# Four state slots, the last block's sum directly behind its scan, and chunk steps written out instead of looped

## The diff under test

- `h` gets four slots (`HB`) instead of two; the scan's waits for a free slot look four states back instead of two.
- ScalarE's evacuations of blocks 0, 1, 2 stand behind the exponentials 1, 2, 3 instead of 0, 1, 2.
- VectorE sums the last block of state n-1 behind scan 3 of state n; before, it summed that of n-2 behind scan 0 of state n. `gate_first` moves from g = 5 to 6.
- TensorE turns block 0 back at b = 3, and blocks 1 and 2 at b = 0 and 1 of the next state; before, blocks 0 and 1 at b = 2 and 3, and block 2 at b = 0.
- `x2T` becomes another name for `hT`, with a wait of `hT_copy` on `lg_mm`.
- The loop over pairs of steps is gone: all 19 steps are written out.

```diff
 CT = CB * P
 NC = TOK // CT
 NG = 4
+HB = 4
 EPS = 1e-5
 E, TOPK, FF = 8, 4, 512
 KF = FF // P
...
 
         b_rows = sb("b_rows", [P, 2, NG, CT])
         dbu = sb("dbu", [P, 2, 2, CT])
-        h = sb("h", [P, 2, KJ, CT])
+        h = sb("h", [P, HB, KJ, CT])
         h_last = sb("h_last", [P, NS, KJ])
         hs = sb("hs", [P, SB, DI])
         y_last = sb("y_last", [P, 2, DI])
...
         n_nb = sb("n_nb", [P, CB])
         x1 = sb("x1", [P, CB, DM])
         xn = sb("xn", [P, CB, DM])
-        x2T = sb("x2T", [P, KD, CT])
+        x2T = hT
 
         p_y = ps("p_y", [P, KJ * SB * P])
         p_da = ps("p_da", [P, 2, CT])
...
 
         def steps(eng, body):
 
-            first, pairs = 6, (NC - 2 - 6) // 2
-
             def run_of(v):
                 return {"pre": v < NC, "front": 1 <= v < NC + 1, "main": 2 <= v < NC + 2, "back": 3 <= v}
 
-            for v in range(first):
-                body(Span(v, v, v), v % 2, run_of(v))
-            with eng.Fori(0, pairs) as i:
-                for v in (first, first + 1):
-                    body(Span(i * 2 + v, v, v + 2 * (pairs - 1)), v % 2, run_of(v))
-            for v in range(first + 2 * pairs, NC + 3):
+            for v in range(NC + 3):
                 body(Span(v, v, v), v % 2, run_of(v))
 
         def tokens_of(dram, c):
...
             def keep_last(c, n):
                 wait(eng, s["scan_done"], c, lambda i: NS * KJ * i + KJ * (n + 1))
                 alone(eng, s["pool_carrier"])
-                eng.tensor_tensor(h_last[:, n, :], h[:, n % 2, :, CT - 1],
+                eng.tensor_tensor(h_last[:, n, :], h[:, n % HB, :, CT - 1],
                                   keep_chunk[:, bass.ds(c.i, 1)].to_broadcast([P, KJ]), ALU.mult).then_inc(s["last_done"], 1)
 
             def keep_halo(c):
...
             def hT_copy(c, k):
                 wait(eng, s["xT_done"], c, lambda i: KD * i + k + 1)
                 wait(eng, s["z_mm"], c, lambda i: KJ * i)
+                wait(eng, s["lg_mm"], c, lambda i: i - 2)
                 eng.activation(hT[:, k, :], p_m[:, :], ACT.Identity,
                                bias=ln_gb[:, 1, k:k + 1], scale=ln_gb[:, 0, k:k + 1]).then_inc(s["hT_done"], 1)
 
...
                                 y_start(front, 1 - par)
                         if run["back"] and g in (59, 61):
                             x2_copy(back, (g - 59) // 2)
-                        if b < SB and n == 0:
+                        if b and n == 0:
                             if run["back"]:
-                                evacuate(back, 1 - par, NS - 1, b)
-                        elif b < SB and run["main"]:
-                            evacuate(main, par, n - 1, b)
+                                evacuate(back, 1 - par, NS - 1, b - 1)
+                        elif b and run["main"]:
+                            evacuate(main, par, n - 1, b - 1)
                         if run["back"]:
                             if g == 0:
                                 take_stat(back)
...
                     wait(eng, s["dbu_done"], c, lambda i: 2 * NS * i + 2 * n + j // 2 + 1)
                 if j == 0:
 
-                    wait(eng, s["fwd_done"], c, lambda i: NS * CB * i + CB * (n - 1))
+                    wait(eng, s["fwd_done"], c, lambda i: NS * CB * i + CB * (n - HB + 1))
                     wait(eng, s["last_done"], c, lambda i: NS * (i - 1) + n + 1)
 
-                    wait(eng, s["last_done"], c, lambda i: NS * i + n - 1)
-                eng.tensor_tensor_scan(h[:, n % 2, j, :], p_da[:, j % 2, :], dbu[:, j // 2, j % 2, :],
+                    wait(eng, s["last_done"], c, lambda i: NS * i + n - HB + 1)
+                eng.tensor_tensor_scan(h[:, n % HB, j, :], p_da[:, j % 2, :], dbu[:, j // 2, j % 2, :],
                                        h_last[:, n, j:j + 1], ALU.mult, ALU.add).then_inc(s["scan_done"], 1)
 
             def sum_last(c, par, n):
...
                         g = n * KJ + j
                         if run["main"]:
                             scan(main, n, j)
-                        if j == 0:
-                            if n <= 1:
+                        if j == CB - 1:
+                            if n == 0:
                                 if run["back"]:
-                                    sum_last(back, 1 - par, NS - 2 + n)
+                                    sum_last(back, 1 - par, NS - 1)
                             elif run["main"]:
-                                sum_last(main, par, n - 2)
+                                sum_last(main, par, n - 1)
                         if run["back"]:
-                            if g == 5:
+                            if g == 6:
                                 gate_first(back, 1 - par)
                             if g == 10:
                                 gate_last(back, 1 - par)
...
                 else:
                     wait(eng, s["evac_done"], c, lambda i: NS * SB * i + SB * n + max(b - 1, 0))
                 for j in range(KJ):
-                    mm = eng.transpose(p_ht[:, b % 2, j * P:(j + 1) * P], h[:, n % 2, j, b * P:(b + 1) * P], ident[:, :])
+                    mm = eng.transpose(p_ht[:, b % 2, j * P:(j + 1) * P], h[:, n % HB, j, b * P:(b + 1) * P], ident[:, :])
                 mm.then_inc(s["fwd_done"], 1)
 
             def add_back(c, n, b):
...
                         if n == 0:
                             if run["back"]:
                                 turn_states(back, NS - 1, b)
-                                if b == 0:
-                                    add_back(back, NS - 2, 2)
-                                if b >= 2:
-                                    add_back(back, NS - 1, b - 2)
+                                if b < 2:
+                                    add_back(back, NS - 2, b + 1)
+                                if b == 3:
+                                    add_back(back, NS - 1, 0)
                         elif run["main"]:
                             turn_states(main, n - 1, b)
-                        if g == 4 and run["back"]:
-                            add_back(back, NS - 1, 2)
+                        if g in (4, 5) and run["back"]:
+                            add_back(back, NS - 1, g - 3)
                         if run["main"]:
-                            if n > 1 and b == 0:
-                                add_back(main, n - 2, 2)
-                            if n and b >= 2:
-                                add_back(main, n - 1, b - 2)
+                            if n > 1 and b < 2:
+                                add_back(main, n - 2, b + 1)
+                            if n and b == 3:
+                                add_back(main, n - 1, 0)
                             if g in (8, 9, 12, 13):
                                 add_skip(main, (8, 9, 12, 13).index(g))
                         if run["front"]:
```

## The program it belongs to

```python
dA = jnp.exp(jnp.einsum('bld,dn->bldn', dt, A))          # 512 channels, 16 states
dBu = jnp.einsum('bld,bln->bldn', dt * u, Bm)
def step(hc, inp):
    dA_t, dBu_t, C_t = inp
    hc = dA_t * hc + dBu_t
    y_t = jnp.einsum('bdn,bn->bd', hc, C_t)
    return (hc, y_t)
...
y = jnp.transpose(ys, (1, 0, 2)) + u * D
y = y * jax.nn.silu(z)
out = jnp.einsum('bld,dm->blm', y, W_out)
```

## Baseline

| what | value |
|---|---|
| time, median of 3 | 4434.86 us (4431.17 to 4439.31) |
| profiled execution: time / span | 4430.39 / 4428.6 us |
| TensorE busy | 3273.6 us (74%) |
| VectorE busy | 2566.5 us (58%) |
| ScalarE busy | 2204.4 us (50%) |
| GpSimd busy | 2636.6 us (60%) |
| scan, VectorE, 1024 of them | 1295.2 us, 1278 ns each |
| turn of states, TensorE matmuls, 4096 | 714.8 us, 305 ns each |
| evacuation, ScalarE, 768 | 526.7 us, 686 ns each |
| exponential, ScalarE, 1024 | 699.8 us, 687 ns each |

### One profiled run, no edit

One profiled execution on the slowest core, in us unless ns is written; L12 is line 12 of the kernel. 1 busy time (PEld: TensorE's weight loads), 2 busy tenths in 40 slices (PEclk: granted clock), 3 DMA queues, 4 the chain that ended last, 5 costly groups with the idle time before them and its releaser, 6 DMA issues. The chain is left out here.

```text
span 4428.6 us, 60413 instructions
## 1 busy us (share of the span) xinstructions
PE 3273.6 (74%) x17500; PEld 2501.9 (56%) x17501; DVE 2566.5 (58%) x3079; ACT 2204.4 (50%) x3833; POOL 2636.6 (60%) x2089
## 2 busy tenths in 40 slices
PE   5888788878877877787876351019999999999930
PEld 1555555555655555555555230018888888888830
DVE  1677777766766767677767630005555555555534
ACT  3766666656666766676666210014444444444410
POOL 1566656656666656666667466756666666666620
PEclk8999889978988988898888655559999999999965
DMA  1111111111111111121111397556666666666644
GB/s 50 34 39 44 48 44 44 39 49 39 43 44 41 46 44 36 42 52 40 41 32 43 133 316 230 192 185 192 171 174 175 184 177 172 172 174 183 176 95 152
DMA packets 249891, 463.58 MB, mean 105 GB/s; under 512 B 16712, under 2 KB 196048, under 8 KB 239456
## 3 DMA queue, kind: packets, MB, share of 16 engines
q1 hardware_dynamic: 162720, 356.57, 25.5%
q0 software_dynamic: 53184, 71.08, 9.7%
q10 hardware_dynamic: 33792, 33.56, 2.6%
HBM read 335.02 MB, written 126.12 MB: 104 GB/s over the span
## 5 line engine op out<-in xcount | busy, mean ns | idle before, releaser
L666 DVE TENSOR_TENSOR_SCAN h<-p_da,h_last,dbu 128x512 f32<-128x512 f32 x1024 | 1295.2, 1278 | 663.6 <-ACT p_da L439 568.4
L333 POOL TENSOR_TENSOR dbu<-w,b_rows 128x1024 f32<-128x1024 f32 x512 | 1207.1, 2358 | 381.4 <-DVE h L666 381.0
L771 PEld LDWEIGHTS p_ht<-ident,h 128*128 128x128 f32 x4096 | 546.9, 157 | 836.9 <-issue 356.1
L771 PE MATMUL p_ht<-ident,h 128*128 128x128 f32 x4096 | 714.8, 305 | 381.5 <-DVE y_last L676 198.0
L446 ACT ACTIVATE hs<-p_ht,c_t 128x512 f32<-128x512 f32 x768 | 526.7, 686 | 613.0 <-PE p_ht L771 610.8
L439 ACT ACTIVATE p_da<-dt,a_neg 128x512 f32<-128x512 f32 x1024 | 699.8, 687 | 51.1 <-DVE h L666 28.0
L1565 POOL DMA_INDIRECT y_d<-res,tokens x284 | 443.1, 1560 | 367.1 <-ACT res L1477 205.7
L780 PE MATMUL p_y<-ident,hs 128*128 128x128 f32 x3072 | 508.9, 293 | 19.2 <-DVE yg L683 19.2
L1555 POOL TENSOR_TENSOR act_lo<-act,act_hi 128x512 fp32r<-128x512 f32 x284 | 404.4, 1528 | 129.2 <-ACT act_hi L1470 127.4
L1506 DVE TENSOR_SCALAR gate<-p_g,b_gu 128x512 f32<-128x512 f32 x284 | 211.8, 746 | 416.2 <-PE p_g L1397 416.0
L1397 PE MATMUL p_o<-dn,act_hi 128*128 x2272 | 419.0, 285 | 15.3 <-ACT res L1477 15.2
(11 more groups left out here) (205 smaller groups left out, 4998.5 us busy)
## 6 DMA issues: line engine op xcount, KB each, us to landing
gu<-gu_d SPq DMA_DIRECT2D x71, 2048.0 KB, 8.6
b_rows<-scan_b SPq DMA_DIRECT2D x64, 1024.0 KB, 8.7
x_rows<-xs_d SPq DMA_DIRECT2D x71, 516.0 KB, 8.5
rows<-xn_d ACTq DMA_DIRECT2D x64, 512.0 KB, 4.2
gu_d<-gu_cut SPq DMA_DIRECT2D x8, 2048.0 KB, 7.8
x_in<-in_x SPq DMA_DIRECT2D x16, 512.0 KB, 9.7
xb<-in_x SPq DMA_DIRECT2D x16, 512.0 KB, 9.6
x_d<-x SPq DMA_DIRECT2D x16, 512.0 KB, 2.9
```

What stands on the lines that cost most here:

```text
L333: eng.tensor_tensor(dbu[:, jp], w[:, par, 2 * jp:2 * jp + 2, :], b_rows[:, n // NG % 2, n % NG, :].unsqueeze(1).to_broadcast([P, 2, CT]), ...
L666: eng.tensor_tensor_scan(h[:, n % 2, j, :], p_da[:, j % 2, :], dbu[:, j // 2, j % 2, :], h_last[:, n, j:j + 1], ALU.mult, ALU.add).then_in ...
L771: mm = eng.transpose(p_ht[:, b % 2, j * P:(j + 1) * P], h[:, n % 2, j, b * P:(b + 1) * P], ident[:, :])
```

## On the chip

Faster: a run takes 2.3% less time than it did.

The changed kernel takes 4335.12 us (median of 4 runs, 4331.56 to 4339.92), beside 4437.09 us for the kernel before. The ratio is 0.977, with a 95% interval of 0.975 to 0.9789: it is 102 us faster, where 275 us were forecast.

What follows compares the result with a forecast made beforehand. The prediction took a cycle of waits between engines, with no engine full, to set the pace of 146.8 us a chunk. 4435 - 256 (order) - 20 (loop) = 4159, predicted as 4160 us, range 4030 to 4310.

Steps and rivals of the forecast that it cites:

- The forecast for the order: Sixteen chunk steps: 16 us a chunk off VectorE's wait, to about 131 us a chunk, 256 us in all.
- the 36 us per chunk that VectorE waits for ScalarE's exponentials: Chunk steps: part of a cycle of waits between engines said to set the pace; 16 us of it would go.
- TensorE's 115 us of work a chunk: Chunk steps: TensorE's work within 146.8 us, mostly what is left after the change; its sequence would not pack fully.
- three openings: Chunk cycle: exponential 1 freed from an evacuation, last block's sum before the next first scan, four slots freeing scans from turns.
- The bound from matmuls per stretch: Loop: 594 + 632 matmuls looped against 642 + 639 written out; 4.3% over eight chunks, at most 50 us, 20 counted.
- The feared stalls of 20 us a chunk: Written-out steps: fetching stalls queues in eight chunks, wait gain only 7 us a chunk, 4483 us; chance of slower 0.04.
- The wait added for the shared hT/x2T: Shared hT/x2T buffer: the added wait lies long in the past; no arithmetic added or removed.

## Afterwards

### Why the prediction was right in direction and wrong in size

**The main cause.** The kernel became 102 us faster (ratio 0.977, 0.975 to 0.9789). Of this, 41 us come from the loop's removal: the old order with its steps written out took 4387.2 us beside 4428.7 us. The other 60 us come from the new order: measured beside these two, the kernel with the new order and the steps written out took 4326.8 us, there with two slots, which changed nothing. Moving the sum alone gave 20 us of the 60, and the rest came with the evacuations and turns back moved as well. The forecast for the order was 256 us.

**The step that failed.** The prediction took the 36 us per chunk that VectorE waits for ScalarE's exponentials as one cycle (scan, turn, evacuation, exponential) that sets the pace, took 16 us off it, and took the same 16 us off the chunk. The first half of that step came near: from 300 to 2000 us the wait went from 421.4 us over 727 scans to 288.8 us over 762, that is, with 64 scans a chunk, from 37.1 to 24.3 us (37.4 in the old order with its steps written out). The second half failed: with the steps written out in both orders, a chunk in the middle (2 to 13 of 16, counted from 0) fell from 146.75 to 143.37 us, by 3.4 and not by 13. Three things are seen in its place.

**First, TensorE was already the limit where the cycle ran without other hindrance.** In states 4 and 5 TensorE was busy 13.46 of 13.46 us at full clock in the old order and 13.47 of 13.47 in the new, and both states took 6.7 us each in both orders. VectorE's waits between the scans only moved behind the last of them. Timeline of VectorE in state 4, old order with the steps written out:

```profile
1884.00 1.28 DVE L659 TENSOR_TENSOR_SCAN h<-p_da,h_last,dbu 128x512 f32<-128x512 f32 x1
1885.20 0.72 DVE L669 SCALAR_TENSOR_TENSOR y_last<-p_ht,c_t,y_last 128x512 f32<-128x512 f32 x1
1886.41 1.28 DVE L659 TENSOR_TENSOR_SCAN h<-p_da,h_last,dbu 128x512 f32<-128x512 f32 x1 [0.48 <-ACT p_da L432]
1888.14 3.88 DVE L659 TENSOR_TENSOR_SCAN h<-p_da,h_last,dbu 128x512 f32<-128x512 f32 x3 [0.45 <-ACT p_da L432]
```

The same state in the changed kernel:

```profile
1848.47 4.84 DVE L661 TENSOR_TENSOR_SCAN h<-p_da,h_last,dbu 128x512 f32<-128x512 f32 x4 [0.69 <-ACT p_da L433]
1853.76 0.75 DVE L671 SCALAR_TENSOR_TENSOR y_last<-p_ht,c_t,y_last 128x512 f32<-128x512 f32 x1 [0.45 <-PE p_ht L766]
1855.20 4.84 DVE L661 TENSOR_TENSOR_SCAN h<-p_da,h_last,dbu 128x512 f32<-128x512 f32 x4 [0.69 <-ACT p_da L433]
```

The four scans now run as one train, and then 0.45 us are spent on the turn of block 3 and 0.69 us on the next exponential; the period stays 6.73 us. That TensorE is the cause is shown by taking work from it. With three of the convolution's four taps left out, the new order's states 4 and 5 fell to 5.4 us and the old order's only to 6.4 us, and the new order was worth 129 us instead of 60 (4335.8 against 4206.9 us). The prediction had TensorE's 115 us of work a chunk, but as an average over 146.8 us, and so as 32 us of room. It isn't even: it fills states 4 and 5 whole. But this is only a part of the shortfall: 129 us, with the taps left out, is still half of the 256 that were forecast.

The Trainium skill, page "Perfetto Trace Analysis", section "Identifying the Most-Contended Engine", calls matmul busy time a poor measure of how close TensorE is to its roofline, and would use MFU (the share of peak arithmetic) and the share of weight loads. No run here gives the MFU; the share of weight loads was 8.83 of 13.47 us, 66%, in a stretch where removing matmuls, with their weight loads, shortened the time. Its section "Optimization Strategy" says that the most-contended engine can change over a kernel's regimes; the trace agrees, with TensorE busy throughout in states 4 and 5 and ScalarE the busiest in state 6, 11.4 of 13.2 us.

**Second, much of the wait for ScalarE isn't this cycle.** State 6 takes 13.2 us in both orders. ScalarE's timeline in it, changed kernel:

```profile
1868.07 1.28 ACT L494 ACT_TABLE_LOAD   x1
1869.37 1.91 ACT L494 ACTIVATE sz<-sz 128x2048 f32<-128x2048 f32 x1
1871.18 1.89 ACT L490 ACTIVATE u<-u 128x2048 f32<-128x2048 f32 x1
1873.09 1.28 ACT L584 ACT_TABLE_LOAD   x1
1874.39 1.30 ACT L433 ACTIVATE p_da<-dt,a_neg 128x512 f32<-128x512 f32 x2
```

VectorE's next scan there:

```profile
1875.11 1.28 DVE L661 TENSOR_TENSOR_SCAN h<-p_da,h_last,dbu 128x512 f32<-128x512 f32 x1 [7.14 <-ACT p_da L433]
```

Two table loads and two silus of 2048 columns hold the exponentials for 6.3 us, and the scan waits 7.14 us. This wait was there in every order: 6.5 us in the old one with its steps written out, 5.8 with the sum's move alone. That it would go with the silus is read from the trace and wasn't tried.

**Third, waits came back elsewhere.** Against the old order with its steps written out, VectorE waits 4.0 us more per chunk for the turn of block 3 ahead of the sum (47.3 / 11.91 chunks; none before), 2.4 us more for dbu (19.5 to 48.4 us in all), 1.6 us more ahead of the second gate (3.7 to 23.0) and 1.6 us ahead of a scan for which the profile shows no releaser (18.6; none before). That is 9.6 of the 13.1 us that its wait for ScalarE fell by, and the 3.5 us left are nearly the chunk's 3.4; VectorE's busy time was 107.1 us a chunk in both orders. The long sum in the dt block rose from 2.62 to 4.23 us (medians; 3.0 in most chunks of the old order written out), because a dbu of GpSimd now runs beside it for 2.1 us; before, it did so for 0.1 to 0.9 us. Holding that dbu back brought the sum to 2.33 us and the kernel to 4313.7 us (ratio 0.9736, 0.9719 to 0.9752), about 15 us less than without this wait.

**The slots.** The prediction counted four slots as one of three openings: a scan no longer waits for the turn of the state two before. That was wrong. In the kernel before, VectorE's scans waited for a turn for 0.5 us in all from 300 to 2000 us, and with two slots the changed kernel has the same ratio, 0.9768 against 0.977. The sum of that earlier state now stands ahead of the scan on VectorE and waits for the same turn.

**The loop.** The prediction bounded the loop's removal by 50 us and counted 20; it was 41 us. The bound from matmuls per stretch held, and the share counted was too small. Three jumps back, at which VectorE stood still for about 7 us each, make up half of it. The feared stalls of 20 us a chunk didn't show: written out, the old order took 146.7 us a chunk. The wait added for the shared hT/x2T costs nothing that the trace shows, as predicted: ScalarE's wait ahead of that copy grew from 1.6 to 21.8 us from 300 to 2000 us, but for the matmuls that make its input.

States 8, 9 and 13 became longer in the new order (7.9 to 10.1, 8.2 to 8.8 and 12.1 to 12.7 us). The sum's move brought this: with it alone they took 10.1, 9.1 and 12.7 us. By which path stays open for states 8 and 9; in state 8 TensorE's granted clock was 0.77 on average, against 1.00 in the old order written out, which may be a part of it and wasn't tested. In state 13 the long sum was tested, by holding the dbu back. The places of the evacuations and the turns back were never moved without the sum.

### What to carry to other kernels

Split the repeating part into its steps before taking an average wait as one cycle: list the period of each step and which engine is busy all through it, and count a gain only in steps where none is. A wait that a reordering removes is time only if the engines behind it have room; here the wait for ScalarE fell by 13 us a chunk and, at equal code layout, the chunk by 3.4. Before adding buffers, look whether another instruction on the same queue already waits for what frees them.

### What the runs showed of the hardware

VectorE's long sum in the dt block, both of whose large inputs lie in SBUF, took longer by nearly as much as GpSimd's dbu ran beside it. With the dbu held back it took 2.33 us with nothing beside it; in the kernels before and after, overlaps of 0.10, 0.47, 0.85 and 2.08 us went with 2.33, 2.62, 3.00 and 4.23 us, so that the shortest overlap added nothing, and of the others all but about 0.18 us was added. The profile books this as a longer instruction, not as a wait. The Trainium skill, page "SBUF — State Buffer", section "Who interferes with whom", says that a VectorE instruction with two SBUF inputs contends with a GpSimd instruction that reads SBUF, and that the shared ports are held under an exclusive lock; the trace agrees, with 1.90 us added by 2.08 us of overlap.

At each jump back of the loop over all engines VectorE stood still for 7.0 to 7.3 us, ScalarE for 6.1 to 7.0 and TensorE for 6.7 to 8.5, with nothing in the profile that they waited for; GpSimd worked on through a first part of it, 2.7 us. With the steps written out these pauses were gone.

TensorE's clock fell after it had waited idle behind VectorE's dt block. Timeline of TensorE's matmuls in the changed kernel:

```profile
1220.25 0.66 PE L766 MATMUL p_ht<-ident,h 128*128 128x128 f32 x4 [1.01 <-ACT hs L440]
1229.06 1.12 PE L766 MATMUL p_ht<-ident,h 128*128 128x128 f32 x4 [7.72 <-DVE h L661]
```

And the granted clock there, in the last column but two of the view by stretches:

```profile
1215.00:1221.00 6.00, 4.44 (x35) 3.87 (x36) 4.53 (x5) 6.00 (x10) 5.01 (x9) 1.00 0.00 1
1229.00:1232.00 3.00, 2.94 (x14) 2.94 (x15) 3.00 (x4) 2.12 (x4) 2.82 (x3) 0.50 0.00 0
```

After 7.72 us without work the granted clock was 0.50, the lower of its two levels (1.2 instead of 2.4 GHz), and four turns took 1.12 us instead of 0.66. So here a long block on VectorE cost TensorE time in the work behind it as well.
